# Routing, norm beats and context slots of a transformer block kernel on one core

### What is the reference?

```python
x = x + xattn0(layernorm(x), ctx, mask)  # attention to ctx, self attention (16 heads), feed-forward 512;
                                         # each closed by a norm with gain and bias
x = x + moe(layernorm(x))                # shared experts (1024) + 8 experts, the 2 best of each token
x = x + xattn1(layernorm(x), ctx)        # one head: tokens to ctx and ctx to tokens, mixed by a gate
x = x + moe2(layernorm(x))               # 8 experts, each takes the 33 best tokens of 128
```

### Which lines change?

It does six things, which share nothing but the beats in which they stand.

1. `choose` finds the two largest logits with one maximum instruction for each of the four sequences, marks them by comparison, and numbers equal ones by a scan; a new `select` at d = 32 finishes the choice and the counts. `choose` also forms the difference of the two logits. `margin` keeps one copy. The exponential and `shares` are done once, for all groups, behind the last group.
2. DVE's apply of LNA moves from d = 13 (behind the maxima, at the end of the beat) to d = 14 (right behind the maxima of the next beat) for all units but 0 and 11.
3. ACT's apply of LN0 moves two beats later.
4. The bias of the feed-forward's closing norm is added to the residual on POOL at d = 21 and not to the norm at d = 25.
5. PE's `t2` of groups 0 to 3 moves behind `s1` in its beat. The load of the shared experts' weights is cut from one DMA into six, at beats 44 to 84.
6. The second group's context products of the second attention move from d = -3, -1 and -9 (slots 9, 11 and 3) to d = -11, -10 and -9 (slots 1, 2 and 3).

```diff
+def context_slot(g, k):
+
+
+    return (-11, -10, -9)[k] if g == 1 else (-3, -1, -9)[k]
+
+
+def context_count(g, k):
+
+    return 3 * NU + 3 * g + ((1, 2, 3)[k] if g == 1 else (2, 3, 1)[k])
+
+
...
-                if n == 40:
-                    e.dma_start(Wc, A["pc"][:, 0:3072]).then_inc(d_wc, 16)
+                if n in range(44, 92, 8):
+                    w = slice(512 * ((n - 44) // 8), 512 * ((n - 44) // 8) + 512)
+                    e.dma_start(Wc[:, w], A["pc"][:, w]).then_inc(d_wc, 16)
...
-                        if d == 28:
+                        if g >= 4 and d == 28:
                             t2(g)
...
+                for g in range(4):
+                    if n - 8 * SPOS[g] == 28:
+                        t2(g)
...
             def choose(g):
 
+
                 Lg = grp(LG, g)
-                other = Lg.unsqueeze(2).to_broadcast([128, GB, 8, 8])
-                own = Lg.unsqueeze(3).to_broadcast([128, GB, 8, 8])
-                tri = CST[:, C_TR:C_TR + 64].unsqueeze(1).to_broadcast([128, GB, 64])
-                c1, c2 = (a.rearrange("p b e f -> p b (e f)") for a in (CMP, CM2))
+                cand, seen = RP.rearrange("p k b e -> p (k b e)"), CMP[:, 0].rearrange("p e f -> p (e f)")
+                top = TOP[:, :, 0:2].rearrange("p b k -> p k b")
+                k4 = seen.rearrange("p (k b e) -> p k b e", k=2, b=GB)
                 L.wait_ge(v_lg, g + 1)
-                L.tick(e.tensor_tensor(CM2, other, own, ALU.is_equal))
-                L.tick(e.tensor_tensor(CMP, other, own, ALU.is_gt))
-                L.own_done()
-                L.tick(e.tensor_tensor(c2, c2, tri, ALU.mult))
-                L.own_done()
-                L.tick(e.tensor_tensor(c1, c1, c2, ALU.add))
-                L.own_done()
-                L.tick(e.tensor_reduce(f2(PRE), CMP.rearrange("p b e f -> p (b e) f"), AX, ALU.add))
-                L.own_done()
-                L.tick(e.tensor_scalar(RR[:, 0], PRE, 0.0, None, ALU.is_equal))
-                L.tick(e.tensor_scalar(RR[:, 1], PRE, 1.0, None, ALU.is_equal))
+                for b in range(GB):
+                    L.tick(e.max(TOP[:, b, :], Lg[:, b, :]))
+                L.own_done()
+                for k in range(2):
+                    L.tick(e.tensor_tensor(RP[:, k], Lg, top[:, k].unsqueeze(2).to_broadcast([128, GB, 8]), ALU.is_equal))
+                L.tick(e.tensor_tensor(M2[:, 0], top[:, 0], top[:, 1], ALU.is_equal))
+                L.tick(e.tensor_tensor(DEN[:, GB * g:GB * g + GB], top[:, 1], top[:, 0], ALU.subtract))
+                L.own_done()
+                L.tick(e.tensor_tensor_scan(seen, CST[:, C_M8:C_M8 + 64], cand, 0.0, ALU.mult, ALU.add))
+                L.own_done()
+                L.tick(e.tensor_tensor(k4[:, 1], k4[:, 1], M2[:, 0].unsqueeze(2).to_broadcast([128, GB, 8]), ALU.subtract))
+                L.own_done()
+
+            def select(g):
+
+                cand, seen = RP.rearrange("p k b e -> p (k b e)"), CMP[:, 0].rearrange("p e f -> p (e f)")
+                L.tick(e.scalar_tensor_tensor(RR.rearrange("p k b e -> p (k b e)"), seen, 1.0, cand, ALU.is_equal, ALU.mult))
                 L.own_done()
                 if g:
                     L.wait_ge(p_cum, g)
@@ -1295,16 +1316,12 @@
 
             def margin(g):
 
-                R, P = rr()
                 L.wait_ge(v_sel, g + 1)
-                L.tick(e.tensor_tensor(P, both(grp(LG, g)), R, ALU.mult))
-                L.tick(e.tensor_copy(SELX[:, :, 0], CUM[:, :, GB]))
-                L.own_done()
-                L.tick(e.tensor_reduce(M2, RP, AX, ALU.add))
-                L.own_done()
-                if g:
-                    L.wait_ge(a_ex, g)
-                e.tensor_tensor(DEN, M2[:, 1], M2[:, 0], ALU.subtract).then_inc(v_ex, 1)
+                ins = e.tensor_copy(SELX[:, :, 0], CUM[:, :, GB])
+                if g < NG - 1:
+                    L.tick(ins)
+                else:
+                    ins.then_inc(v_ex, 1)
...
-            def shares(g):
-                gb = slice(GB * g, GB * g + GB)
-                w0, w1_ = WT[:, 0, gb], WT[:, 1, gb]
-                L.wait_ge(a_ex, g + 1)
+            def shares():
+
+                w0, w1_ = WT[:, 0, :], WT[:, 1, :]
+                L.wait_ge(a_ex, 1)
...
+                    if i not in (0, 11) and d == 14:
+                        ln_apply(LNA, i, grp(XB, g), grp(XB, g))
...
-                        if d == (41 if g < 4 else 37):
-                            shares(g)
+                        if g == NG - 1 and d == 37:
+                            shares()
...
                         if d == 32:
+                            select(g)
                             margin(g)
                         if d == 31:
...
-                    if d == 13:
+                    if i in (0, 11) and d == 13:
                         ln_apply(LNA, i, grp(XB, g), grp(XB, g))
...
-                        if d == 33:
-                            L.wait_ge(v_ex, g + 1)
+                        if g == NG - 1 and d == 33:
+                            L.wait_ge(v_ex, 1)
                             e.activation(DEN, DEN, ACT.Exp).then_inc(a_ex, 1)
...
-                    if kind == "c" and i > 1 and n == first(i) + (i > 2):
+                    if kind == "c" and i > 1 and n == (8 * i - 19 if i > 2 else first(i)):
                         ln_apply(LN0, g, grp(XB, g), grp(XO, g))
...
-                        L.tick(affine(x2, "fo_g", "fo_be"))
+                        L.tick(e.tensor_tensor(x2, x2, bcast(R_["fo_g"], GB), ALU.mult))
                         L.own_done()
                         e.tensor_tensor(grp(XO, g), grp(XO, g), x2, ALU.add).then_inc(g_f1, 1)
...
+                    if kind == "s" and d == 21:
+                        L.tick(e.tensor_tensor(grp(XO, g), grp(XO, g), bcast(R_["fo_be"], GB), ALU.add))
```

More of the change, by code:

```diff
@@ L1323, in places @@
                 L.own_done()
[L1324 removed]
+                L.tick(e.tensor_reduce(IDF[:, :, gb], RP, AX, ALU.add))
                 L.own_done()
[L1326 to L1327 removed]
+                e.tensor_copy(IDX.bitcast(I32)[:, :, gb], IDF[:, :, gb]).then_inc(v_idx, 1)
+                L.tick(e.tensor_scalar(M2, IDF[:, :, gb], float(E1 * CAP1), None, ALU.min))
                 L.own_done()
                 e.tensor_copy(IDG.bitcast(I32)[:, :, gb], M2).then_inc(v_idg, 1)
[L1331 to L1334 removed]
+            def shares():
+                w0, w1_ = WT[:, 0, :], WT[:, 1, :]
+                L.wait_ge(a_ex, 1)
                 L.tick(e.tensor_scalar(w1_, DEN, 1.0, None, ALU.add))
```

35 lines of the change are left out of this document (16 added, 19 removed).

### Where does the old version spend its time?

One profiled execution on the slowest core, in us unless ns is written; L12 is line 12 of the kernel. 1 busy time (PEld: TensorE's weight loads), 2 busy tenths in 40 slices (PEclk: granted clock), 3 DMA queues, 4 the chain that ended last, 5 costly groups with the idle time before them and its releaser, 6 DMA issues.

```text
span 1138.5 us, 23362 instructions
## 1 busy us (share of the span) xinstructions
PE 989.6 (87%) x8694; PEld 771.1 (68%) x8694; DVE 676.0 (59%) x2162; ACT 590.1 (52%) x1350; POOL 468.6 (41%) x752
## 2 busy tenths in 40 slices
PE   4888888797888878978998999988887897898998
PEld 2666555566565656767787888766776686787877
DVE  4556664767676777557684333366788458366241
ACT  4667668686766767633333333223432644645553
POOL 5245544646657574575552000222554335213010
PEclk8788888889788989989999999989998999998999
DMA  7644442222322212000001333300000241330511
GB/s 182 167 133 126 113 123 71 67 71 58 90 66 77 72 41 80 11 12 8 6 4 37 103 102 90 114 15 12 20 22 14 64 118 27 70 94 19 149 57 56
DMA packets 72224, 78.58 MB, mean 69 GB/s; under 512 B 8389, under 2 KB 64052, under 8 KB 71984
## 3 DMA queue, kind: packets, MB, share of 16 engines
q1 hardware_dynamic: 66384, 69.61, 21.9%
q0 software_dynamic: 4096, 6.84, 2.8%
q10 hardware_dynamic: 1632, 0.64, 0.3%
HBM read 38.25 MB, written 11.68 MB: 44 GB/s over the span
## 4 chain that ended last, share of the span: by engine, by line
PE 50%; DVE 19%; POOL 11%; ACT 10%; issue 6%; DMA 2%; SPq 1%; DVEq 0%; POOLq 0%; ACTq 0%
PE pb L1060 5%; PE pb L1050 4%; PE pb L790 4%; PE pb L887 3%; PE pb L874 3%; PE pb L876 3%; PE pb L747 3%; PE pb L636 2%; DVE arena L1196 2%; POOL arena L1950 2%; DVE XB L1158 2%; PE pb L781 2%; PE pb L782 2%; DVE arena L1354 2%; DVE arena L1350 2%
## 5 line engine op out<-in xcount | busy, mean ns | idle before, releaser
L1196 DVE TENSOR_REDUCE arena<-pb 128x4 f32<-128x308 f32 (+1 forms) x256 | 136.2, 575 | 74.5 <-PE pb L603 74.3
L1665 ACT ACTIVATE arena<-pb 77x512 f32<-77x512 f32 (+1 forms) x256 | 138.8, 598 | 58.2 <-PE pb L619 57.6
L2106 POOL DMA_INDIRECT arena<-yd,arena x64 | 63.6, 994 | 140.3 <-issue 140.3
L1720 ACT ACTIVATE arena<-pb 128x256 f32<-128x256 f32 x128 | 48.9, 384 | 128.9 <-PE pb L782 123.1
L1948 POOL TENSOR_SCALAR arena<-arena 128x4 f32<-128x4 f32 x48 | 10.0, 208 | 227.4 <-DVE arena L1151 226.0
L636 PE MATMUL pb<-arena 77*32 77x128 f32 (+1 forms) x2048 | 93.5, 307 | 0.0
L781 PE MATMUL pb<-XLT,arena 128*128 128x256 f32 x256 | 78.2, 387 | 2.1 <-DVE arena L1354 2.1
L603 PEld LDWEIGHTS pb<-arena 64*128 64x128 bf16 x1024 | 30.9, 104 | 68.4 <-issue 32.2
L782 PE MATMUL pb<-XLT,arena 128*128 128x256 f32 x256 | 77.1, 383 | 0.0
L2027 POOL DMA_INDIRECT xd<-XB,arena x64 | 64.1, 1002 | 29.6 <-issue 19.6
L1886 ACT ACTIVATE arena<-pb,arena 128x264 f32<-128x264 f32 x128 | 54.6, 484 | 40.7 <-PE pb L1050 40.6
(11 more groups left out here) (232 smaller groups left out, 2445.1 us busy)
## 6 DMA issues: line engine op xcount, KB each, us to landing
arena<-arena SPq DMA_DIRECT2D x190, 128.0 KB, 2.5
arena<-in_pe SPq DMA_DIRECT2D x32, 514.5 KB, 3.6
arena<-in_pr SPq DMA_DIRECT2D x8, 768.0 KB, 5.0
arena<-arena SPq DMA_DIRECT2D x43, 77.0 KB, 2.4
xd<-arena SPq DMA_DIRECT2D x8, 320.0 KB, 3.5
arena<-xd SPq DMA_DIRECT2D x8, 320.0 KB, 5.6
yd<-arena SPq DMA_DIRECT2D x8, 320.0 KB, 5.1
XO<-in_x SPq DMA_DIRECT2D x8, 256.0 KB, 3.7
```

Source lines behind the costliest of these rows:

```text
L1196: e.tensor_reduce(NM[i % 2][0][:, b, 4 * h:4 * h + 4, h2], bk[B + h2][:, 0:4 * nk].rearrange("p (t k) -> p t k", t=4), AX, ALU.max, negate ...
L1665: e.activation(PT[n % 2][0:nk, 512 * hf:512 * hf + 512], bk[2 + hf][0:nk, :], ACT.Exp, scale=SC8).then_inc(a_exp, 1)
L2106: e.indirect_dma_start(G[x % 8], None, yd, bass.IndirectOffsetOnAxis(ap=IDG.bitcast(U32)[:, k, b:b + 1], axis=0), bounds_check=None, oob_i ...
```

### How fast was the old version?

| what | value |
|---|---|
| median of three executions | 1141.02 us (1137.52 to 1141.6) |
| the profiled execution | 1140.32 us, span 1138.5 us |
| mean granted clock of PE | 0.928 of full |
| busy share of the span | PE 87%, DVE 59%, ACT 52%, POOL 41% |
| first stage up to the last attention beat | about 36 to 480 us |
| its tail with shared experts and routing | to about 613 us |
| experts / second attention / last block | to about 735 / 880 / 1138 us |

### What was expected?

No engine alone was taken as the bound; engines wait for each other and PE also runs slowly. Terms 7 + 10 + 5 + 0 + 5 + 2 = 29 us off 1140.32 gave 1111 us, range 1094 to 1130.

### Did it help?

Faster: a run takes 3.2% less time than it did.

The changed kernel takes 1102.13 us (median, 1099.28 to 1109.1), against 1139.37 for the kernel before beside it: a ratio of 0.9681, interval 0.9627 to 0.9736. The profiled execution took 1104.57 us (span 1102.8, clock 0.941).

The account below looks back on a forecast made before the run.

Parts of the forecast that it names:

- routing: DVE's `choose` and `shares`: 2.3 us saved per group, 18 for eight; 10 us of it on the path.
- apply: DVE's LNA apply one beat later: 11 us of stalls removed, 4 lost in other units, net 7 us.
- bias and `t2`: POOL's norm bias off the way to ACT's apply and `t2`: five PE waits shorter by at most 1.27 us; 5 us.
- weights and LN0: Six weight loads and ACT's later LN0 apply: nothing, as no unit's DMA wait stood out and ACT was not full.
- context products: Second attention, PE's 3.77 us wait at the second product: between 1.4 and 5.2 us, taken as 2.
- clock: PE's six low-clock stretches directly behind named stalls: at most 22 us could come back, taken as 5.
- 4 us for units 5, 7, 9 and 13: LNA apply leaves a beat with room on DVE for one perhaps without: 1.11 us each, between 0 and 4.4 lost.
- above 0.90: Sign of being right: PE's clock between 176 and 445 us rises above 0.90.
- The first, the waits come back: Freed PE runs into ACT, the next unit's DMAs and DVE; half the sum kept, 1126 us; chance 0.20.
- The second, POOL's hold: POOL holds one new short DVE instruction per group, 12 us of DVE time lost; 1123 us; chance 0.07.
- The third: Moved LNA apply delays POOL's next root, costing 49 us against 29 gained; slower, 1160 us; chance 0.05.
- a sign of failure: POOL's waits for the apply grow past 10 us each and its next root comes late.

Follow-up runs that it names:

- idle work ahead of `t2`: Changed kernel with three idle matmuls added on PE ahead of `t2`'s wait in groups 0 to 3; 1103.21 us, ratio 0.971 to the kernel before.
- three parts: Kernel before with the LNA apply at d = 14, the new routing, and the norm bias with `t2`; 1107.21 us, ratio 0.9766.
- POOL moved: Changed kernel with POOL's addition of the attention's output bias at d = -3 instead of 4 from c4 on; 1105.64 us, ratio 0.9732.
- the two with the idle work: Changed kernel with idle matmuls ahead of `t2`, 1103.21 us; the same with POOL's attention output bias also moved to d = -3, 1098.54 us.

### Why was the prediction right, and where its sizes were off?

Taking the runs in order and each step as a difference of ratios, of 1139 us, the parts are as follows. They come to 32.4 us; the change itself, on another chip, is at 36, which the intervals allow. Each row below the first is a difference of two ratios with 0.2 to 0.5% on each, so with some 5 us either way; only the first is clear of noise by itself, and the others lean on the stages and waits above.

| step | term | measured |
|---|---|---|
| routing, alone | 10 | 15.9 |
| apply, beside the routing | 7 | 6.7 (alone 3.4) |
| bias and `t2`, beside both | 5 | 4.0 (alone 0.7) |
| weights and LN0, beside these three | 0 | 5.8 (alone 2.2) |
| context products | 2 | not told from 0 |
| clock | 5 | no term of its own |

**Apply.** That 6.7 us meet the term of 7 is luck: it is another sum, and the interval is wide. In beats 16 to 47 the move is worth 11 to 13 us where I had 3.8 of stalls and 3.6 at the low clock. What I put against it, 4 us for units 5, 7, 9 and 13, was in kind what happened (4.9 us lost in the middle), but in another place: `on` of the next unit behind the old `choose`, and it came back once `choose` was short.

**Routing.** This is the term that was mis-sized: 15.9 instead of 10. From the first to the last instruction of each, DVE's `choose`, `margin` and `shares` took 46.7 us over the eight groups before; with the routing alone `choose`, `select`, `margin` and `shares` take 23.1. So 2.95 us a group, where I had 2.3. The two halves missed in opposite ways. `choose` and `margin` went from 34.2 us to 21.7 with `select`: 12.5 us, where 0.5 a group made 4. `shares` gave 11.1 us, where 1.8 a group made 14.4: the 1.80 us that I read as the price of a clean one holds 0.9 us in which POOL held L1340, a `shares` without that takes 0.84, and one `shares` stays, which the 18 us forgot. The path kept two thirds of the saving, where I had taken a little over half. In the changed kernel a clean `choose` reads, in part:

```profile
325.87 0.36 DVE L1293 MAX8 arena<-arena 128x8 f32<-128x8 f32 x4
...
326.55 0.19 DVE L1298 TENSOR_TENSOR arena<-arena 128x4 f32<-128x4 f32 x1
...
327.10 0.19 DVE L1302 TENSOR_TENSOR arena<-arena 128x32 f32<-128x32 f32 x1
```

Four maxima are 0.36 us, not 0.8, and `choose` 1.4 us. The old code was also held longer than the one row that I priced: 5.2 us in group 1 where 2.95 is usual.

**Bias and `t2`.** Right in place, and in what each wait lost, but it shows only beside the routing, which lets PE reach `t2` earlier: the waits rose to 11.4 us and fell by 1.27 each, and the one in the tail from 4.3 to 3.0. That the total came out at 4.0 beside a term of 5 is within a wide interval.

**Weights.** "PE's waits for spread DMAs are 5.6 us over six units, no unit stands out, so nothing" was true of the kernel before, in which PE came late to beat 45 through the stall of beat 38. Without that stall the wait is 3.4 us, and beats 40 to 47 lose 4.7 us with the six loads where the three other parts are in. By the medians that is 5.8 us in company, but the two profiled executions differ by only 1.3, since beats 48 to 126 took 3.4 more. What is late next, once that stall is gone, was a question that I put to the apply and not to this load.

**Clock.** Early it rose from 0.83 to 0.94, so that about 33 us fewer were spent at the half clock (an estimate from the two windows), far more than the 5 us of the term need; in the middle from 0.87 to 0.89, and I had said above 0.90. The idle work ahead of `t2` shows that a higher clock there need not be time: the eight beats that PE shortened were followed by eight in which it waited for DVE, and that `choose` was held by POOL there is in the rows. That ACT and POOL set the pace in turn as well is argued from PE's waits and not tested by itself.

**Context products.** Not told from 0 beside a term of 2, which had a floor of 1.4: the wait that went came back as one of 2.4 us for DVE.

**The rivals.** The first, the waits come back, is what the apply did alone and, for its own waits, the routing; together the waits of `tf` went. PE's waits for spread DMAs in beats 0 to 47 rose from 5.6 to 8.2 us, as this rival said, which is small beside the 19 us won there. The second, POOL's hold, is real: in the changed kernel `choose` takes 2.5 us in groups 1 and 3 instead of 1.4, and `select` up to 1.7 instead of 0.7, about 5 us in all, but the old code was held for as long or longer (its `shares` in group 0 among it: that none was held there is true of `choose` alone). The third did not come: POOL's waits for the apply reached 10.7 us, which I had named a sign of failure, and its `affine` still came in time for `tf`, which waits at most 0.9 us in the middle, and then for `on`; early, at beat 14, PE waits 1.2 us for `affine`, where it was 0.7 before. A long wait on an engine that has nothing late behind it costs nothing.

**Left open.** The middle takes 286.6 us with three parts and 290.0 with LN0 and the weights added; which of the two costs these 3 us wasn't tried. The last block takes 254.2 us in the profile of the change and in that with POOL moved, and 250.8 to 250.9 in all the others, the clock being 0.97 and 0.99 in the change and with the context products put back. The two kernels with 254.2 both have the context edit, and no kernel without it shows this; but the two with the idle work have the edit as well and show 250.8. Whether the edit has a part in it is not known.

### What carries over to other kernels?

When engines take turns as the bound, price an edit beside the others that it comes with: here the apply alone won 13 us in 32 beats and lost 4.9 of them behind an old `choose`, which a second part made short, and the six loads of the weights won 4.7 us in eight beats, of which it showed 0.7 as long as PE came late to them. Before counting a clock that comes back as time, ask which engine sets the pace of the next eight beats; filling a stall with idle work raised the clock and moved no time that can be measured, since DVE was held by POOL in the next beats. Short DVE instructions with two inputs are best kept out of the beat in which POOL works on large tiles: here ten short ones took 3.6 us there instead of 1.4.

### What did the runs show of the hardware?

Four maxima of 8 elements a row took 0.36 us together, less than two of the 0.285 us rows on 128 elements. PE's clock stayed at its upper level through a stall of 1.29 us followed by idle matmuls, and fell in the same place in the kernel before, with 1.9 us of idling. An instruction of DVE with two inputs on 4 elements a row took 1.24 us beside an instruction of POOL of 1.30 us, and 0.19 without; one with a single input took 0.18 us beside such an instruction. With the apply moved, one load of the weights (3072 columns) made PE wait 3.4 us for other DMAs; six loads of 512 left 0.5 us of such waits there.
